# Two steps at a time on TensorE in a three-layer attention kernel

### Which function is being tuned?

```python
def _mha(q_in, kv_in, mask, ...):
    q, k, v = heads(_linear(q_in, wq, bq)), heads(_linear(kv_in, wk, bk)), heads(_linear(kv_in, wv, bv))
    scores = jnp.einsum('bhqd,bhkd->bhqk', q, k) / jnp.sqrt(D_K)
    scores = jnp.where(mask == 0, -1e9, scores)
    attn = jax.nn.softmax(scores, axis=-1)
    return _linear(jnp.einsum('bhqk,bhkd->bhqd', attn, v), wo, bo)
...
x = _layernorm(tgt + _mha(tgt, tgt, tgt_mask), ln1_g, ln1_b)
x = _layernorm(x + _mha(x, enc_output, src_mask), ln2_g, ln2_b)
x = _layernorm(x + _linear(relu(_linear(x, ffn_w1, ffn_b1)), ffn_w2, ffn_b2), ln3_g, ln3_b)
# second module, no mask
x = _layernorm(x + _mha(x, ctx), ln_gamma, ln_beta)
```

### What was edited?

TensorE's list goes over the steps in pairs: scores and shifted scores of both steps, then values of both, then for each of the two steps the max transpose, the output-row transpose, the output transpose, the output rows and the projections. The order in which the ring's banks are handed out follows. The output-row transpose and its copy by ScalarE move from step 10 to step 9 of a unit. The transposed maxima get a tile of 128 columns, zeroed once, of which 48 are used, so the transpose is 128 by 128. The other engines' lists are otherwise the same.

```diff
-    "o transpose": 7, "o normalize": 8, "on transpose": 10, "on evacuation": 10, "wo": 11, "residual": 12,
+    "o transpose": 7, "o normalize": 8, "on transpose": 9, "on evacuation": 9, "wo": 11, "residual": 12,
...
-    for s, i in steps:
-        n = CH * s + i - UNIT_STEP["scores"]
-        if 0 <= n < CH * UNITS:
-            users.append(("S", n))
-        users += [task for task in tasks_at(s, i) if task[0] != "F2b"]
+    for s, i in steps[::2]:
+        both = [(s, i), (s, i + 1)]
+        for s, i in both:
+            n = CH * s + i - UNIT_STEP["scores"]
+            if 0 <= n < CH * UNITS:
+                users.append(("S", n))
+        for s, i in both:
+            users += [task for task in tasks_at(s, i) if task[0] != "F2b"]
...
-        nparts = sb("nparts", [128, 2, 3, H], BF16)
+        nparts = sb("nparts", [128, 2, 128], BF16)
...
+            def max_transpose(u):
+                pe.wait_ge(nparts_done, u + 1)
...
+                nc.tensor.transpose(ps[:, BK_X, 0:S // 2].bitcast(BF16), nparts[:, u % 2, :], identb[:, :]).then_inc(mt_ready, 1)
...
+            def o_transpose(u):
+                pe.wait_ge(o9_evac, u + 1)
+                if u > 0:
+                    pe.wait_ge(onorm_done, u)
+                pe.wait_ge(mt_evac, done_before("o transpose", u, "max transpose", True))
...
+                for j in range(CH // 2):
+                    last = nc.tensor.transpose(ps[:, BK_X, j * S:(j + 1) * S], o9[:, j, :], ident[:, :])
+                last.then_inc(ox_ready, 1)
...
+            for s, i in steps[::2]:
+                for j in (i, i + 1):
+                    n = CH * s + j - UNIT_STEP["scores"]
+                    if 0 <= n < CH * UNITS:
+                        scores(n // CH, n % CH)
+                    if 0 <= s < UNITS:
+                        shifted_scores(s, j)
+                for j in (i, i + 1):
+                    n = CH * s + j - VALUES
+                    if 0 <= n < CH * UNITS:
+                        values(n)
+                for j in (i, i + 1):
+                    u = unit_at(s, j, "max transpose")
+                    if u is not None:
+                        max_transpose(u)
+                    u = unit_at(s, j, "on transpose")
+                    if u is not None:
+                        on_transpose(u)
+                    u = unit_at(s, j, "o transpose")
+                    if u is not None:
+                        o_transpose(u)
+                    u = unit_at(s, j, "wo")
+                    if u is not None:
+                        output_rows(u)
+                    for kind, g in tasks_at(s, j):
+                        group_task(kind, g)
...
+            gp.memset(nparts[:, :, :].rearrange("p n e -> p (n e)"), 0.0).then_inc(padded, 1)
```

### What does the profiler show before the change?

How to read it: one execution, slowest core, us unless ns; L and a number is a source line. 1 busy time by engine, 2 the same in 40 slices (tenths; PEclk the granted TensorE clock), 3 DMA queues, 4 the chain that set the end, 5 groups by cost and what they waited for, 6 DMA issues and landing times.

```text
span 393.7 us, 9514 instructions
## 1 busy us (share of the span) xinstructions
PE 335.5 (85%) x3472; PEld 211.1 (54%) x3472; DVE 232.4 (59%) x601; ACT 190.2 (48%) x405; POOL 177.4 (45%) x326
## 2 busy tenths in 40 slices
PE   4416339998996999998979999999999999879992
PEld 1303215655663665664645666666657657656651
DVE  5409123667752565663745738937947946958634
ACT  3201113554552645563645754754764673646770
POOL 5735551542730461651642623833833833853331
PEclk9959666999998999996997999999999999999996
DMA  6663992395594281390470650650560370590100
GB/s 180 117 77 51 144 122 47 79 155 203 75 130 70 54 101 17 65 103 7 80 87 23 87 62 16 89 67 16 87 69 9 78 85 5 81 109 6 32 30 27
DMA packets 31697, 28.95 MB, mean 74 GB/s; under 512 B 5538, under 2 KB 30354, under 8 KB 31378
## 3 DMA queue, kind: packets, MB, share of 16 engines
q1 hardware_dynamic: 31652, 28.35, 47.3%
HBM read 7.71 MB, written 1.05 MB: 22 GB/s over the span
## 4 chain that ended last, share of the span: by engine, by line
PE 76%; issue 7%; DVE 6%; DMA 5%; SPq 4%; ACT 1%; POOLq 0%; DVEq 0%; POOL 0%; ACTq 0%
PE ps L480 16%; PE ps L443 12%; PE ps L462 10%; PE ps L439 4%; PE ps L458 4%; PE ps L580 4%; PE ps L533 4%; PE ps L539 4%; SPq L370 3%; PE ps L516 3%; PE ps L567 3%; PE ps L525 3%; PE ps L586 3%; PE ps L519 2%; PE ps L560 2%
## 5 line engine op out<-in xcount | busy, mean ns | idle before, releaser
L734 DVE TENSOR_REDUCE negm<-ps 128x4 f32<-128x512 f32 x192 | 129.2, 681 | 122.1 <-PE ps L443 116.8
L633 ACT ACTIVATE probs<-ps 128x512 f32<-128x512 f32 x192 | 114.5, 596 | 123.7 <-PE ps L462 122.5
L480 PE MATMUL ps<-probs,vst 128*32 128x128 f32 x1536 | 83.6, 291 | 0.5 <-ACT o L640 0.5
L443 PE MATMUL ps<-kst,qst 97*128 97x256 bf16 x384 | 78.0, 286 | 6.8 <-issue 6.8
L462 PE MATMUL ps<-qst,kst 103*128 103x128 bf16 x768 | 77.4, 224 | 0.0
L462 PEld LDWEIGHTS ps<-qst,kst 103*128 103x128 bf16 x768 | 60.7, 100 | 15.2 <-issue 3.1
L443 PEld LDWEIGHTS ps<-kst,qst 97*128 97x128 bf16 x384 | 33.9, 101 | 47.8 <-issue 35.8
L439 PE MATMUL ps<-mqk,identb 128*128 128x512 bf16 x64 | 27.0, 422 | 23.7 <-DMA qst<-partQ 12.4
L480 PEld LDWEIGHTS ps<-probs,vst 128*32 128x32 f32 x1536 | 30.7, 109 | 21.9 <-issue 1.6
L946 POOL TENSOR_TENSOR restK<-fullK,partK 128x512 f32<-128x512 f32 x12 | 13.9, 1154 | 57.8 <-DVE partK L721 57.8
L906 POOL CAST nparts<-negm 128x16 bf16<-128x16 f32 x48 | 9.7, 202 | 59.5 <-DVE negm L734 59.3
(11 more groups left out here) (81 smaller groups left out, 480.0 us busy)
## 6 DMA issues: line engine op xcount, KB each, us to landing
kst<-partK SPq DMA_DIRECT2D x144, 64.0 KB
qst<-partQ SPq DMA_DIRECT2D x72, 128.0 KB, 5.9
norm<-in_mask_qk SPq DMA_DIRECT2D x4, 256.0 KB, 6.3
res<-in_x_tok SPq DMA_DIRECT2D x4, 256.0 KB, 6.9
hid<-in_mask_k SPq DMA_DIRECT2D x1, 1024.0 KB, 8.3
w<-in_weights SPq DMA_DIRECT2D x1, 1024.0 KB, 7.4
ct<-in_ctx_t SPq DMA_DIRECT2D x4, 256.0 KB, 7.1
out<-fin SPq DMA_DIRECT2D x4, 256.0 KB, 2.5
```

The source lines that it names most:

```text
L443: last = mm(bank[:, 256 * j:256 * j + 256].rearrange("p (a k) -> p a k", a=2), q[0:K_SCORES, p, tok], k[0:K_SCORES, p, :, tok], start=not ...
L480: last = mm(ps[32 * c:32 * c + 32, BK_PV, (i // 2) * S:(i // 2 + 1) * S], vst[g % STACKS][:, 2 * b + i // 2, 128 * odd + 32 * c:128 * odd ...
L633: nc.scalar.activation(probs[:, n % PROBS, :, :].rearrange("p h q -> p (h q)"), ps[:, BK_ST + n % 2, :], ACT.Exp).then_inc(exp_done, 1)
L734: v.tensor_reduce(negm[:, u % MAXIMA, 4 * c:4 * c + 4], ring("S", n).rearrange("p (h k) -> p h k", h=4), AX.X, ALU.max, negate=True).then_ ...
```

### How long did it take before?

| what | value |
| --- | --- |
| median of three runs | 392.41 us |
| profiled execution, its span | 393.7 us |
| PE busy | 335.5 us (85%) |
| DVE, ACT, POOL busy | 232.4, 190.2, 177.4 us |
| PE busy in 100-150, 150-200, 200-250, 250-300, 300-350 us | 46.65, 47.87, 46.37, 49.19, 48.17 us |
| granted TensorE clock, mean of the span | 0.926 |
| PE in the chain that ended last | 76% |
| ACT copy of the transposed maxima, L646 | 1.54 us for six |

### What happened to the run time?

Slower: a run takes 2.5% more time than it did.

The changed kernel takes 401.6 us against 391.0 us before, a ratio of 1.0248 (95% interval 1.0184 to 1.0311); timed a second time it took 398.4 us, a ratio of 1.0178 (1.0110 to 1.0246).

What follows compares the result with a forecast made beforehand. The prediction took TensorE to bound the kernel where the change acts, and summed 392.4 - 34 (saving) + 25 (bank stall) + 10 (normalization) + 3 (group work) = 396 us, 8 times in 10 between 381 and 408.

Steps and rivals of the forecast that it cites:

- The saving: TensorE, 48 units: one entry and exit of four-tile values per pair, 0.50 us, plus padded max transpose, 0.2 us; 34 us less.
- The bank stall: Output transpose directly behind the max transpose waits for ScalarE's copy out of their shared bank: 0.53 us per unit, 25 us.
- the three terms named: Parts of the wait before the output transpose: max transpose 0.24 us, ScalarE's copy 0.26, hand-over some 0.08.
- The normalization: Output-row transpose at the pair's end waits for VectorE's normalization: 0.3 us in 32 units without mask, 10 us.
- group work: VectorE's work for groups lengthens the output-row transpose's wait for the normalization by a few us, 3 in the sum.
- The step that failed: TensorE, over 92% busy from 100 to 350 us, bounds the kernel; only its order and the new waits count.
- both sides of it: The sum's 34 us removed from TensorE's work, against 25, 10 and 3 us of waits added.
- the two stalls: Output transpose waiting for ScalarE's bank copy, 25 us, and output-row transpose waiting for VectorE's normalization, 10 us.

### Why was the prediction right, and where its sum was off?

**The main cause.** The kernel became slower because taking two steps at a time puts consumers in TensorE's list directly behind work that another engine has still to finish. Two such waits grew: the output transpose waits for ScalarE's copy out of the shared bank (18.1 us, 40 times), and the output-row transpose for VectorE's normalization (11.0 us, 24 times; 1.2 us before). With the max transpose and the normalization each moved one step earlier in the changed kernel, it took 388.0 us instead of 398.4: together the two waits cost 10.4 us, all of the slowdown of 7 to 10 us.

**Direction and time.** 396 us was forecast, within 381 to 408, with slower by over 1% (0.44) somewhat likelier than faster by over 1% (0.33); 401.6 and 398.4 us were measured, 2.5 and 1.8% slower.

**The saving (34 us forecast).** The mechanism was right: entering and leaving the four-tile values once per pair made a pair 1.56 us long, where two steps took 1.80. TensorE's busy time fell by 24.6 us, less than forecast, in part because the latency of a matmul with a stall behind it counts as busy: of the 0.62 us that a bank stall cost, the waits show 0.45, so 40 stalls hide some 7 us (an estimate). The Trainium skill, "TensorEngine Tiling (Array Packing)", section "Key Properties", says that a change of tiling mode drains TensorE. The trace fits that, with 0.25 us for the way in and out of the four-tile values; that a drain is what takes this time, no row shows.

**The bank stall (25 us forecast).** As an event it was right: 0.68 us from the max transpose to the output transpose, 0.62 more than the 0.06 of a padded max transpose behind which nothing waits, 40 times, which is 25 us. The transpose (0.23 us) and the copy (0.27) were as reckoned and the hand-overs longer (0.18 us, not 0.08); the three terms named add up to 0.58 us, not to the 0.53 that went into the sum. As a price it was wrong. The kernel in its old step order with this stall alone added (and a padded max transpose) showed 20.2 us of waiting and took 396.2 us, against 388.6 without the stall: 7.6 us, or some 9 by the ratios to the kernel before of each round.

**The normalization (10 us forecast, and 3 for group work).** The row says 11.0 us, 10.0 of them after 203.8 us, where no mask is added: 0.5 us in 20 units, where 0.3 us in each of 32 had been reckoned. Normalizing one step earlier alone brought nothing (400.2 us): half of the wait stayed, since the residual sum, behind the same reduction, was needed too, and most of the rest went into gaps and another wait.

**The step that failed** is the first one: that TensorE's own order and its new waits are all that counts, so that savings and stalls add up in the time. They do not. At the start of each group of four units the first scores wait in the code for the group's stacks, which go through projections, VectorE, GpSimd and DMAs, and at six of these starts TensorE stands idle. The profile names no releaser for these gaps, but the times fit the query stack: at the last three of them, in the kernel before, the changed one, and the two with padding and with the stall, the scores begin 5.4 to 6.7 us after the last of the stack's six DMAs was issued, and such a DMA takes a median of 5.6 to 5.9 us to land. When TensorE gets faster by padding alone (the old step order with the 128-column max transpose), the gaps grow from 17.7 to 20.2 us; when it is slowed by the bank stall, they shrink to 12.5 us, for the stack does not come later: its DMAs before the gap near 176 us were issued from 165.5 us on with padding alone and from 165.8 us on with the stall, although TensorE reached that gap 2.3 us later. So a stall spread over the units is in part paid out of the gap to come, and a saving is in part lost there. Padding the max transpose alone brought only 1.2% (388.6 us), half of its 10 us.

Between these two kernels the clock did about as much. With padding alone TensorE was busy some 35 us at a granted clock of 0.50, with the stall added some 15 us; a step that takes 0.90 us at the full clock took 1.53 at 0.50, so the 20 us between them are worth some 8 us (an estimate from these numbers). Behind a gap of 2.80 us the clock stood at 0.50 for 6 us; behind one of 0.89 us in the kernel with the stall it stayed at 1.00, but behind another of 0.90 us there it fell. That the stall keeps the clock up by shortening gaps is therefore not shown; that the clock was higher in all four of its runs is.

That the sum still came near is in part luck: both sides of it were too large, for the saving and the two stalls are cut by the same second path, and the errors offset each other. Also missed were three smaller waits of the same kind between group tasks (7.8 us in rows, 0.6 before).

**What stays open.** With both large waits moved away the changed kernel's TensorE was busy 19.1 us less than with padding alone, but the time was the same (388.0 and 388.6 us); the gaps at group starts (24.9 us) and several small waits made up the difference. Which of these would have to go first for the pairs to pay was not tried.

### What carries over to other kernels?

Before batching work on an in-order engine, list each pair of instructions in a batch of which the second needs another engine to finish with the first; each can cost the hand-over, here 0.62 us, unless the producer goes into the batch before. Price savings and stalls against the next gate (here the start of a group), not as sums of rows: what is won or lost before a gate that other engines set came only partly through here. And when one of two waits is taken away and nothing comes back, look for the other behind it: here the two moves gave 2.8 us and nothing alone, and 10.4 together.

### What did the runs show of the hardware?

A transpose to 48 columns behind 128-column matmuls began 0.32 us after the start of shifted scores that need 0.22, and held up the next matmul for 0.17 us; padded to 128 columns it began after 0.22 us (257.06 to 257.28) and held it up for 0.06 (257.34). So in these rows the output width alone costs some 0.2 us of TensorE per use; over all 48 uses its busy time fell by 8.2 us, 0.17 each. The rows of the kernel before (first) and of the padded one:

```profile
261.06 0.39 PE L462 MATMUL ps<-qst,kst 103*128 103x128 bf16 x4
...
257.06 0.39 PE L462 MATMUL ps<-qst,kst 103*128 103x128 bf16 x4
257.28 0.22 PE L561 MATMUL ps<-identb,nparts 128*128 128x128 bf16 x1
257.34 0.28 PE L567 MATMUL ps<-ident,onorm 128*128 128x128 f32 x1
```

And the kernel with the bank stall alone, with 20.2 us of added waiting, had the higher mean clock (0.954 against 0.924 with padding alone) and was busy 3.1 us less for the same work.
